# Shared expert in three token groups instead of two halves, with router logits by token tile

## The edit

The shared expert's tokens are split into three groups: tiles 0 to 3, 4 and 5, 6 and 7. Each group has six product blocks (numbered 0 to 17) as wide as its tokens. The first group's products are spread over the drain slots; its first three downs, the logits of tiles 0 to 6 and the first product of the second group also lie in the drain. Silu and hidden product of a block get tables of their own. The logits are computed with the tokens on the output partitions, one tile at a time, into bank `Y0`, without the copy to `logT` and the transposes. Down tiles alternate between the two `SC` banks. The first job's rows are turned ahead of the last two downs.

```diff
+        GROUPS = [(0, 4), (4, 2), (6, 2)]
+        PRODUCTS = {(TT, 2): (0,), (TT, 3): (1, 2), (TT + 1, 0): (3, 4), (TT + 1, 1): (5,), (TT + 1, 3): (NB,)}
+        DOWNS = {(TT + 1, 2): (0, 1, 2)}
+        SILUS = {(TT, 2): (0,), (TT, 3): (1, 2), (TT + 1, 0): (3, 4), (TT + 1, 1): (5,)}
+        HIDDEN = {(TT, 3): (0,), (TT + 1, 0): (1, 2), (TT + 1, 1): (3, 4), (TT + 1, 2): (5,)}
+        ADDS = {(TT + 1, 2): (0, 1), (TT + 1, 3): (2,)}
...
             def step(g, r, attend, one, two):        # VectorE
...
+                for c in of_slot(HIDDEN, g, r):
+                    shared_hidden(c)
                 if ahead:
                     context_stats(b + 2, g * 2 + (r // 2 + 1), p)
...
-                for c in due_blocks(g, r):
-                    shared_hidden(c)
+                for t in of_slot(ADDS, g, r):
+                    shared_add(t)
...
             dve.tensor_copy(slot, slot_f).then_inc(slots_ready, 1)
+            shared_hidden(NB)
+            shared_hidden(NB + 1)
             link(dve.tensor_scalar(njobs, cnt, 0.0, None, ALU.is_gt))
...
+            shared_add(3)
+            for n in range(NB + 2, 2 * NB):
+                shared_hidden(n)
+            shared_add(4)
+            shared_add(5)
+            for n in range(2 * NB, 3 * NB):
+                shared_hidden(n)
+                if 0 <= n - 2 * NB - 2 < AHEAD:
+                    weights_low(0, n - 2 * NB - 2)
+            for t in range(JT):
+                rows_low(0, t)
+            shared_add(6)
+            shared_add(7)
...
+            def shared_down(t):                      # TensorE
+                i = group_of_tile(t)
+                at = (t - GROUPS[i][0]) * P
+                pe.wait_ge(sh_ready, (i + 1) * NB)
+                at_least(pe, D_evac, t - 1)
+                for c, (_, rows) in enumerate(SBLK):
+                    ins = mm(SC[t % 2][:, :], hsT[i][0:rows, c, at:at + P], Sd_sb[0:rows, c, :], start=(c == 0), stop=(c == NB - 1))
+                ins.then_inc(sD_done, 1)
+
+            def tile_logits(t):
+                pe.wait_ge(wT_ready, t + 1)
+                for k in range(DB):
+                    ins = mm(Y0[:, t * E:(t + 1) * E], qT[:, k, t * P:(t + 1) * P], gate_sb[:, k, :], start=(k == 0), stop=(k == DB - 1))
+                ins.then_inc(lg_done, 1)
...
+                for n in of_slot(PRODUCTS, g, r):    # end of TensorE's step
+                    shared_products(n)
+                for t in of_slot(DOWNS, g, r):
+                    shared_down(t)
+                if is_int(g, TT + 1) and r == 2:
+                    pe.wait_ge(y_evac, B * HG)
+                    for t in range(TT - 1):
+                        tile_logits(t)
...
             turn_end(TT - 1)
-            for half in range(2):                    # logits of all tokens, copy, transposes: out
...
+            tile_logits(TT - 1)
+            shared_products(NB + 1)
...
+            shared_down(3)
+            for n in range(NB + 2, 2 * NB):
+                shared_products(n)
+            shared_down(4)
+            shared_down(5)
+            for n in range(2 * NB, 3 * NB):
+                shared_products(n)
...
-            count = job_count(pe)
-            pe.wait_ge(D_evac, TT)
+            pe.wait_ge(sh_ready, 3 * NB)
             pe.wait_ge(xg_loaded, 16)
             for t in range(JT):
                 turn_rows(t)
+            shared_down(6)
+            shared_down(7)
+            count = job_count(pe)
             with pe.Fori(0, count) as j:
```

More of the change, by code:

```diff
@@ L35, in perceiver_block @@
     SBLK = [(i, min(P, IS - i)) for i in range(0, IS, P)]
+    NB = len(SBLK)
     HR = 512
@@ L188, in perceiver_block @@
         xg = take(JT, D)
-        logT = take(T, rows=E)
         tri = take(P)
@@ L221, in perceiver_block @@
         jobs = take(4, JOBS + 1).bitcast(I32)
-        hsT = featT.rearrange("p c t -> p (c t)")[:, 0:len(SBLK) * HR].rearrange("p (c t) -> p c t", c=len(SBLK))
+        feat_flat = featT.rearrange("p c t -> p (c t)")
+        hsT = [feat_flat[:, 0:NB * 4 * P].rearrange("p (c t) -> p c t", c=NB),
+               work[:, 0:NB * 2 * P].rearrange("p (c t) -> p c t", c=NB),
+               feat_flat[:, 0:NB * 2 * P].rearrange("p (c t) -> p c t", c=NB)]
         T0, T1, K0, K1, S0, S1, Y0, R0 = [bank(n) for n in ("T0", "T1", "K0", "K1", "S0", "S1", "Y0", "R0")]
@@ L335, in perceiver_block @@
         w_loaded = [sem(f"w_loaded{i}") for i in range(NI)]
-        log_done = sem("log_done")
-        logT_ready = sem("logT_ready")
         lg_done = sem("lg_done")
@@ L401, in last_block, with of_slot, group_of, group_of_tile @@
             return (g - 2, r) if two else None
[L405 to L412, removed]
+        GROUPS = [(0, 4), (4, 2), (6, 2)]
+        assert NB == 6
+        PRODUCTS = {(TT, 2): (0,), (TT, 3): (1, 2), (TT + 1, 0): (3, 4), (TT + 1, 1): (5,), (TT + 1, 3): (NB,)}
[3 more added lines that the diff above has]
+        ADDS = {(TT + 1, 2): (0, 1), (TT + 1, 3): (2,)}
+        def of_slot(table, g, r):
+            return table.get((g, r), ()) if isinstance(g, int) else ()
+        def group_of(n):
+            c = n % NB
+            at, tiles = GROUPS[n // NB]
+            return c, SBLK[c], at, tiles * P
+        def group_of_tile(t):
+            return next(i for i, (at, tiles) in enumerate(GROUPS) if at <= t < at + tiles)
         HALVES = [slice(0, TT // 2), slice(TT // 2, TT)]
@@ L769, in shared_hidden, with shared_add @@
             def shared_hidden(n):
-                c, rows = n % len(SBLK), SBLK[n % len(SBLK)][1]
+                c, (_, rows), _, width = group_of(n)
                 dve.wait_ge(ssilu_done, n + 1)
-                dve.tensor_tensor(hsT[0:rows, c, :], silu[0:rows, n % 2, :], UB[n % 2][0:rows, :], ALU.mult).then_inc(sh_ready, 1)
+                dve.tensor_tensor(hsT[n // NB][0:rows, c, :], silu[0:rows, n % 2, 0:width], UB[n % 2][0:rows, 0:width],
+                                  ALU.mult).then_inc(sh_ready, 1)
+            def shared_add(t):
+                dve.wait_ge(sD_done, t + 1)
+                dve.tensor_tensor(x_sb[:, t, :], x_sb[:, t, :], SC[t % 2][:, :], ALU.add).then_inc(D_evac, 1)
             def tile_of(v, g):
@@ L931, in link @@
                 dve.wait_ge(route, links[0])
-            dve.wait_ge(log_done, 1)
-            for half in range(2):
-                dve.tensor_copy(logT[:, half * HR:(half + 1) * HR], UB[half][0:E, :]).then_inc(logT_ready, 1)
-            dve.wait_ge(lg_done, 1)
-            link(dve.tensor_copy(logits, T0[:, 0:TT * E].rearrange("p (i e) -> p i e", e=E)))
+            dve.wait_ge(lg_done, TT)
+            link(dve.tensor_copy(logits, Y0[:, 0:TT * E].rearrange("p (i e) -> p i e", e=E)))
             for i in range(TT):
@@ L954, in _ @@
             dve.wait_ge(count_done, 1)
-            link(dve.tensor_copy(upto, T1[:, TT * E:2 * TT * E].rearrange("p (i e) -> p i e", e=E)))
+            link(dve.tensor_copy(upto, Y0[:, 2 * TT * E:3 * TT * E].rearrange("p (i e) -> p i e", e=E)))
             for i in range(1, TT):
@@ L960, in _ @@
             link(dve.tensor_tensor(off, cnt_in, cnt, ALU.subtract))
-            link(dve.tensor_tensor(slot_e, T1[:, 0:TT * E].rearrange("p (i e) -> p i e", e=E),
+            link(dve.tensor_tensor(slot_e, Y0[:, TT * E:2 * TT * E].rearrange("p (i e) -> p i e", e=E),
                                    off.unsqueeze(1).to_broadcast([P, TT, E]), ALU.add))
@@ L1037, in _ @@
             dve.engine_nop().then_inc(y_stored, 32)
-            for t in range(JT):
-                rows_low(0, t)
             with dve.Fori(0, count) as j:
@@ L1127, in shared_silu @@
             def shared_silu(n):
-                rows = SBLK[n % len(SBLK)][1]
+                _, (_, rows), _, width = group_of(n)
                 act.wait_ge(sgu_done, n + 1)
                 at_least(act, sh_ready, n - 1)
-                act.activation(silu[0:rows, n % 2, :], GB[n % 2][0:rows, :], ACT.Silu).then_inc(ssilu_done, 1)
+                act.activation(silu[0:rows, n % 2, 0:width], GB[n % 2][0:rows, 0:width], ACT.Silu).then_inc(ssilu_done, 1)
             def end_out(h):
@@ L1221, in step @@
                     end_out(g - 3)
-                blocks = due_blocks(g, r)
+                blocks = of_slot(SILUS, g, r)
                 if blocks:
@@ L1240, in _ @@
             end_out(TT - 1)
+            table(SILU_SET)
+            for n in range(NB, 2 * NB):
+                shared_silu(n)
+            table(EXP_LN_SET)
             act.wait_ge(pick_ready, 2)
@@ L1245, in _ @@
             table(SILU_SET)
-            for n in range(len(SBLK), 2 * len(SBLK)):
-                shared_silu(n)
             def weights_high(j, c):
@@ L1263, in rows_high @@
                          turned[t][:, :].rearrange("p (c t) -> p c t", c=DB)[:, :, 0:rows]).then_inc(xgT_high, 1)
+            for n in range(2 * NB, 3 * NB):
+                shared_silu(n)
+                if 0 <= n - 2 * NB - 1 < AHEAD:
+                    weights_high(0, n - 2 * NB - 1)
```

(30 more changed lines are left out.)

## The program it belongs to

```python
x = x + xattn(layernorm(x), ctx)
x = x + ssm(layernorm(x))
h = layernorm(x)                                   # 1024 x 512
logits = h @ gate_w                                # 1024 x 8, top 2 -> routing
shared = (silu(h @ Sg) * (h @ Su)) @ Sd            # Sg, Su: 512 x 704, Sd: 704 x 512
x = x + combine(top2, experts(h)) + shared
```

## The kernel as it stood

| what | value |
|---|---|
| median of 3 runs | 1420.4 us (1420.04 to 1420.82) |
| profiled execution | 1421.54 us, span 1419.8 us |
| TensorE (PE) busy over the span | 1246.9 us, 88% |
| VectorE (DVE) busy | 932.6 us, 66% |
| ScalarE (ACT) busy | 716.4 us, 50% |
| 780 to 820 us: PE busy, DVE busy, granted clock | 24.52, 30.25 of 40 us, 0.79 |
| 820 to 840 us | 15.54, 12.74 of 20 us, 0.83 |
| 840 to 860 us | 20.00, 2.06 of 20 us, 1.00 |
| 900 to 920 us | 19.22, 5.07 of 20 us, 1.00 |
| 920 to 940 us | 13.01, 5.25 of 20 us, 0.83 |

### Profiler output for the unedited kernel

One profiled execution on the slowest core, in us unless ns is written; L12 is line 12 of the kernel. 1 busy time (PEld: TensorE's weight loads), 2 busy tenths in 40 slices (PEclk: granted clock), 3 DMA queues, 4 the chain that ended last, 5 costly groups with the idle time before them and its releaser, 6 DMA issues.

```text
span 1419.8 us, 19966 instructions
## 1 busy us (share of the span) xinstructions
PE 1246.9 (88%) x6502; PEld 954.6 (67%) x6503; DVE 932.6 (66%) x1403; ACT 716.4 (50%) x1726; POOL 92.8 (7%) x143
## 2 busy tenths in 40 slices
PE   3899999989898998989757589889999999999980
PEld 1477776767676776767533234388999889898970
DVE  7233349899898989998899830334555655557663
ACT  1255567676675767667645300134445444455550
POOL 5000000000000000000000040000000000000004
PEclk9999999999999999999868799999999999999995
DMA  6010020201102020200040042224556645566736
GB/s 220 3 52 27 16 96 17 87 25 46 56 14 96 15 85 25 73 27 28 35 153 30 0 147 83 71 86 126 182 157 201 201 124 173 170 201 197 232 119 196
DMA packets 153818, 138.14 MB, mean 97 GB/s; under 512 B 25138, under 2 KB 126820, under 8 KB 151588
## 3 DMA queue, kind: packets, MB, share of 16 engines
q1 hardware_dynamic: 150148, 125.22, 28.0%
q0 software_dynamic: 3616, 12.23, 2.5%
HBM read 122.54 MB, written 12.78 MB: 95 GB/s over the span
## 4 chain that ended last, share of the span: by engine, by line
PE 80%; DVE 10%; issue 4%; ACT 3%; POOL 2%; DMA 1%; DVEq 0%; POOLq 0%; ACTq 0%; SPq 0%
PE K L1351 12%; PE K L1359 11%; PE T L1530 10%; PE K L1530 10%; PE S L1538 8%; PE S L1369 4%; PE Y L1396 3%; PE R L1451 2%; PE K L1305 2%; PE Y L1538 2%; PE T L1414 2%; PE K L1414 2%; DVE work L780 2%; PE S L1515 2%; PE T L1337 2%
## 5 line engine op out<-in xcount | busy, mean ns | idle before, releaser
L1005 DVE TENSOR_TENSOR w_part<-ffn,w_part 128x1536 fp32r<-128x1536 f32 x91 | 159.6, 1756 | 91.1 <-ACT w_part L1257 90.6
L1351 PE MATMUL K<-work 128*128 128x257 f32 x768 | 179.9, 391 | 0.0
L1147 ACT ACTIVATE work<-work 128x124 f32<-128x124 f32 x512 | 157.7, 391 | 27.7 <-DVE work L786 21.0
L1359 PE MATMUL K<-work 128*128 128x512 f32 x384 | 170.0, 592 | 0.0
L1530 PE MATMUL T<-xgT,w_part 128*128 128x256 f32 (+1 forms) x1056 | 157.4, 299 | 10.4 <-issue 7.0
L1530 PEld LDWEIGHTS T<-xgT,w_part 128*128 128x128 f32 x1056 | 150.0, 191 | 20.9 <-issue 12.6
L1351 PEld LDWEIGHTS K<-work 128*128 128x128 f32 x768 | 146.5, 197 | 24.4 <-ACT work L1110 3.4
L1530 PE MATMUL K<-xgT,w_part 128*128 128x256 f32 (+1 forms) x1056 | 155.9, 297 | 0.0
L1257 ACT CAST w_part<-ffn 128x1536 fp32r<-128x1536 f32 x91 | 133.9, 1476 | 26.9 <-PE Y L1538 26.7
L1530 PEld LDWEIGHTS K<-xgT,w_part 128*128 128x128 f32 x1056 | 146.7, 191 | 0.0
L786 DVE TENSOR_TENSOR_SCAN work<-work 128x2048 f32<-128x2048 f32 x32 | 141.4, 4417 | 0.9 <-ACT work L1147 0.3
(11 more groups left out here) (195 smaller groups left out, 1746.3 us busy)
## 6 DMA issues: line engine op xcount, KB each, us to landing
ffn<-in_L_ffn_Wg SPq DMA_DIRECT2D x91, 256.0 KB, 2.9
ffn<-in_L_ffn_Wu SPq DMA_DIRECT2D x91, 256.0 KB, 3.1
ffn<-in_L_ffn_Wd SPq DMA_DIRECT2D x91, 256.0 KB, 3.6
work<-bc_scratch SPq DMA_DIRECT2D x16, 1024.0 KB, 4.6
work<-in_ctx SPq DMA_DIRECT2D x32, 384.0 KB, 3.2
ffn<-slot_rows SPq DMA_DIRECT2D x9, 768.0 KB, 4.6
slot_outs<-y_out SPq DMA_DIRECT2D x8, 512.0 KB, 3.4
x_sb<-in_x SPq DMA_DIRECT2D x2, 1024.0 KB, 6.8
```

The lines of the kernel that those rows point to most:

```text
L1005: dve.tensor_tensor(w_part[:, c % WS, 1, :, :], w_raw[:, c % WS, :, :], w_part[:, c % WS, 0, :, :], ALU.subtract).then_inc(w_low, 1)
L1147: act.activation(later(decay[:, n, :]), later(dt[:, m, :]), ACT.Exp, scale=A_sb[:, m, n:n + 1]).then_inc(decay_ready, 1)
L1351: ins = mm(KV[m % 2][:, 0:N], k_w_sb[:, c, m * P:(m + 1) * P], ctxT[:, p, c, 0:N], start=(c == 0), stop=(c == CB - 1))
L1359: ins = mm(KV[n % 2][:, :], ctxT[:, p, c, n * P:(n + 1) * P], v_w_sb[:, c, :], start=(c == 0), stop=(c == CB - 1))
```

## Timing with the edit

The edit saved 1.7% of the run time.

The changed kernel takes 1396.4 us (median of four, 1395.3 to 1397.8) against 1420.6 us, a ratio of 0.9828 (95% interval 0.9811 to 0.9845): 24.2 us less. The spans of the two profiled runs differ by 25.7 us.

What follows compares the result with a forecast made beforehand. The prediction took TensorE as the bound from the drain's last product matmul to the first expert job. About 26 us saved behind the drain, less some 7 us of later drain end, gave about 19 us: 1401 us, range 1392 to 1411.

Steps and rivals of the forecast that it cites:

- TensorE is the bound behind the drain: From the drain's last product matmul to the first expert job TensorE sets the time; the change takes work out there.
- Half-width products cost half: Eleven half-width product blocks behind the drain take 3.4 to 3.75 us each if a half-width matmul costs half.
- The five downs and eleven half-width product blocks left behind the drain: After the change these take 28 + 40 = 68 us, with some 3 us of bubbles where downs wait.
- the gap of 7.0 us ahead of the first job's matmul: Ahead of the first expert job, 7.0 us that no wait explains were expected to stay in place.
- the drain ends 7 us later: Late hidden blocks, TensorE's slow starts and a late last turn make the state-space drain end some 7 us later.
- 2 to 4 us twice: In the drain VectorE waits this long, two times, for blocks computed only after the turn of the slot before.
- 3 to 5 us: In the second-last drain slot, three downs and 28 logit matmuls make the last turn come this much later.
- The logits of seven tiles: Ahead of the drain's last turn, 28 logit matmuls take 4.6 us, at 0.66 us for four.
- the late end of the drain as a cost: The drain's later end, some 7 us, is taken off the 26 us saved behind it, leaving about 19 us.
- 26 us less behind the drain: Work and bubbles between the drain and the first expert job shrink, saving about 26 us.
- the sum of 97 us for the old stretch: Before, behind the drain: eight downs, six wide blocks and logits, 44 + 41 + 9, with 2.7 us of slow start.
- The other side: Gaps keep TensorE slow through the drain, delaying VectorE and routing: about 1426 us; slower by over 0.2%: chance 0.04.

## Looking back

### Why the prediction was right in direction and range, and where it missed

**The main cause.** TensorE's busy time hardly changed (1246.9 to 1244.0 us over the span); its waits between the last state-space slots and the first expert job fell from 39.2 to 16.3 us, and the first job started at the full clock, which saved 2.3 us more. Some 16 us of that come from work put into idle stretches of the drain and of the routing, and some 8 us from the way into the job loop, hidden behind two queued down tiles. With the first job's rows turned ahead of the last two downs of the old kernel, and no wait for the last sums behind them, it took 1412.5 us, 8.2 us less than before; with that turn and that wait put back in the changed kernel the gain shrank by 8.7 us. Of the 16 us, the waits show 11.0 in the drain, 4.5 in the routing and 0.5 between downs. Only the three downs in the drain were taken out by themselves (6.1 us); how the rest divides between the spread products and the logits by tile is read from the waits and not shown by a run.

**Right: TensorE is the bound behind the drain, and work moved out of that stretch pays.** Half-width products cost half, 1.73 us for eight matmuls against 3.43 us, so smaller groups lost nothing on TensorE. The five downs and eleven half-width product blocks left behind the drain were put at 71 us with their waits; from 834.19 us to the first job they took 70.0 us, the rows' turn among them. With the three downs put back behind the drain the kernel took 6.1 us more, although the drain then ended some 11 us sooner.

**Wrong: the gap of 7.0 us ahead of the first job's matmul was left in place.** The prediction hid VectorE's split of the rows behind the last downs, but kept the gap, since no wait explained it, and did not count the slow matmuls behind it. The gap went from 7.0 to 0.0 us, and the first 24 matmuls from 5.94 to 3.62 us. Most of it is TensorE's own entry into the loop. With the changed kernel's rows turned early but one wait for the last sums ahead of the loop, 6.4 us of gap came back and the kernel took 8.4 us more. What stands behind that wait in the kernel is the reading of the job count, the loop, the reading of the job's value and a branch; no run takes these apart. The old kernel read its count ahead of the same wait and had the gap all the same, so the count alone is not the cause. In the changed kernel the last two downs, 24 matmuls and as many weight loads, run from 893.24 us, and the first job's matmul follows them without a gap. The Trainium skill, page "Advanced Engine Details and Errata", section "Engine Queue Depths", gives TensorE a queue of 64 instructions. The two downs would fit into it, and the trace agrees in that no gap stands behind them. The 6.4 us gap holds one packet of the instruction queue, of 0.02 MB, whose engine the trace does not name; in the changed kernel one such packet moves between 900 and 905 us, while TensorE works. The Trainium skill, page "Runtime: NRT & Kernel Launch", section "Instruction fetch mechanics", says that a taken branch out of the fetched window waits for a fetch by DMA. These packets are in keeping with it, and no run here splits the gap between a fetch and the rest.

**Mis-sized: the drain ends 7 us later.** The last turn came 18.7 us later (826.31 against 807.58 us). VectorE ended its last scan block 10.0 us later. It waited 4.89 us once for a late silu and 1.43 and 0.74 us beside it, where 2 to 4 us twice were expected; that part was nearly right. At the last turn it then waited 9.96 us for TensorE where it had waited 0.75 us, and 3 to 5 us were expected there. The logits of seven tiles took 9.59 us where 4.6 were put down from the price of row turns: the 28 products that the kernel writes are 56 matmuls of 171 ns in the trace. The three downs took 18.99 us instead of 16.6, and began behind a wait of 7.0 us.

**Half right: the late end of the drain as a cost.** What is put ahead of the last turn is gone from the stretch behind it, so a late turn had no price here while TensorE worked. With the seven tiles' logits moved behind the last turn, that turn came 8.7 us sooner and the time stayed (ratio 0.9825 against 0.9828). With the three downs moved behind it, the turn came 11.4 us sooner and the kernel took 6.1 us more. From 797.95 us to the first job TensorE never waits for more than 1 us. The price of the drain is in the waits that are left (6.8 us ahead of a turn, 7.0 us ahead of the downs) and in the lower clock behind them.

**The sum: two terms missed in opposite directions, so its closeness is in part luck.** Expected were 26 us less behind the drain and a drain that ends 7 us later, 19 us together. Measured at the last turn the drain ended 18.7 us later, and from that turn to the first job the stretch fell from 119.9 us (807.58 to 927.47) to 77.9 us (826.31 to 904.22), 42.0 us less. With 2.3 us in the first job that makes 25.6 us in the profiled runs, 24.2 us in the medians. The one term missed by 16 us, the other by 12, and they left the forecast within 5 us. Of the 16 us, 7.0 are the gap ahead of the first job. Another 6.0 us lay in the old kernel between the end of the logits (821.95 us) and the first down, where TensorE waited 4.5 us for the routing, and the sum of 97 us for the old stretch had nothing for them:

```profile
823.32 0.66 PE L1495 MATMUL T<-ident,ffn 8*128 8x8 f32 x8 [1.37 <-DVE ffn L935]
827.06 0.69 PE L1500 MATMUL T<-ffn 128*128 128x64 f32 x2 [3.09 <-DVE ffn L950]
...
827.97 13.94 PE L1515 MATMUL S<-shared,featT 128*128 128x512 f32 x24
```

The changed kernel computes a half-width product block there (834.19 to 837.72 us), and these waits are gone. The stretch from 828 to 918 us was also read as without a gap; a wait of 1.4 us stood in it ahead of the second downs.

**The other side did not come.** Slow matmuls in the drain were feared to make 60 us of work take 100. (That price would give some 1434 us, 40 us more less the 26 saved, and not the 1426 put down.) The granted clock from 738 to 798 us was 0.83 before and 0.90 after; from 798 to 830 us it was 0.84 before and 0.77 after, with TensorE busy 21.23 of 32 us before and all of them after.

### What to carry to other kernels

Where one engine is the bound through a whole stretch, add up its waits before and after instead of following the lateness of each event: work moved into its idle time pays even when it delays the chain that others wait on. Ahead of a data-dependent loop, leave the bound engine some matmuls in its queue and no wait behind them, so that reading the count, entering the loop and branching pass while it works; here that was worth 8 us. The gap that the profile put down to "issue" came from the order of the instructions here and could be removed like a wait. In a sum of terms, take both sides of the change from one boundary in the trace, and count the waits of the old kernel as well as its work.

### What the runs showed of the hardware beyond expectation

The way into the loop took 5.7 us of TensorE when nothing was queued: in the changed kernel with a wait for the last sums ahead of the loop, the last sum ends at 904.28 us, and the first job's matmul starts at 909.97 us.

```profile
903.59 0.69 DVE L790 TENSOR_TENSOR x_sb<-x_sb,S 128x512 f32<-128x512 f32 x1 [4.85 <-PE S L1443]
```

The granted clock fell while TensorE had no wait at all. Windows of the changed kernel over its three downs, its seven tiles' logits, and its first job's matmuls (the granted clock is the third number from the end):

```profile
798.00:816.80 18.80, 18.80 (x36) 7.19 (x36) 17.53 (x14) 4.16 (x15) 0.00 (x0) 0.88 0.00 0
816.90:826.30 9.40, 9.40 (x57) 9.40 (x57) 0.55 (x2) 0.00 (x0) 0.00 (x0) 0.65 0.01 2
```

```profile
904.20:908.00 3.80, 3.80 (x27) 3.78 (x27) 1.14 (x4) 0.00 (x0) 0.00 (x0) 1.00 0.00 0
```

Over the logits it was 0.65, a mix of the full 2.4 GHz and the half level of 1.2 GHz, with TensorE busy 9.40 of 9.40 us; over the downs ahead of them, which follow a wait of 7.0 us, it was 0.88. Within the logits it fell from the full level (1.00 from 804 to 818 us) to the half level:

```profile
820.00:826.30 6.30, 6.30 (x31) 6.30 (x31) 0.00 (x0) 0.00 (x0) 0.00 (x0) 0.50 0.00 0
```

The logits are matmuls of 8 columns in which the weight loads (the second column) are busy all the time. With the logits behind the last turn the clock was 0.74 over them, so their place did not cure it; why it fell no run shows.

In the kernel before, the first job's matmuls behind the gap ran at 0.56:

```profile
927.40:933.40 6.00, 5.93 (x24) 5.94 (x25) 0.00 (x0) 0.00 (x0) 0.00 (x0) 0.56 0.01 3
```
